# Two moves inside each attention half: the output projection ahead of the last scores on TensorE, one mask ahead of the residual addition on VectorE

## The chip, the cores and the metric

The kernel runs on one core of a Trainium2 chip. The metric is the device time of one execution in microseconds (us), as the median of three runs. A core has five engines with a queue each, all served in order: TensorE (PE in the profile, with its weight loads listed apart as PEld), VectorE (DVE), ScalarE (ACT), GpSimd (POOL) and SyncE (SP). They wait for each other through semaphores only. Matmul results go to PSUM, here two score buffers `S[0]`, `S[1]` and two small ones `X[0]`, `X[1]`.

## The reference

A gated cross-attention layer, followed by a mixture-of-experts layer:

```
qh = split_heads(layernorm(x) @ Wq + bq)        # x: 2 x 1024 x 256, 16 heads of 16
kh, vh = split_heads(ctx @ Wk + bk), split_heads(ctx @ Wv + bv)   # ctx: 2 x 77 x 256
attn = sparsemax(qh @ kh.T * HEAD_DIM**-0.5)    # max(z - tau, 0) with sum 1
x = x + tanh(g_xattn) * (merge(attn @ vh) @ Wo + bo)
x = x + tanh(g_ffn) * experts(layernorm(x))     # top-1 of 8 experts, capacity 384, exact gelu
```

Sparsemax needs, for each row and head, the threshold tau at which the clipped scores sum to one. The kernel finds it by Newton's method.

## The kernel before

**Stages.** Setup and the projection of the queries come first, then the attention loop, then a second layer norm with the router, the dispatch of rows by DMA, eight experts, and the sum. The change lies in the attention loop alone.

**The attention loop.** The 2048 rows are 16 chunks of 128 rows: batch element s (0 or 1) times chunk i (0 to 7). Scores of one chunk fill `S[s]`: ten tiles of 128 columns, split in two pieces that are handled one after the other, n = 0 (4 tiles, 512 columns) and n = 1 (6 tiles, 768 columns). For a chunk the steps are:

- `scores` and `guessed` (TensorE): matmuls of keys and queries, then matmuls that subtract a first guess of tau. With the last matmul of `guessed` for a piece, that piece is released to ScalarE.
- four Newton passes. In pass k: `relu` (ScalarE) clips a piece into `r16`; `mask` (VectorE, passes 2 to 4) marks its positive entries in `msk`; `summed` (TensorE) adds up both per head into `X[s]`; `newton` (VectorE) makes the step, `partsT`, out of the sums; `move` (TensorE) subtracts the step from the scores, piece by piece, which releases the next `relu`.
- the output: `relu` of pass 5, `left_out` (VectorE: masks and the remainders `rlo`), `weighted` and `completed` (TensorE, times the values), `corrected` (VectorE), `turn_out` (TensorE transposes into `X[s]`), `turned_out` (ScalarE copies that to `oT`), `project` (TensorE, two matmuls of 256 columns with `wo`, four in the profile's count since each f32 matmul runs as two), `added` (VectorE, the residual addition into `x1`, out of `X[s]`).

**Halves.** Chunks are pipelined by hand. `halves_of_chunks` (line 412) calls `half(f, i, l, j)` on TensorE, ScalarE and VectorE: a half starts chunk (i, f) with passes 1 and 2, finishes chunk (j, l) of the other batch element with passes 3 and 4, and carries chunk (i-1, f), called prev, to its output. Two halves with no loop come first, then a loop of 7 turns with two halves each (f = 0, then f = 1), then one half without new scores, and a plain end for the last chunk. The order of the calls inside each engine's `half` is that engine's queue order; nothing else sets it.

**The queues around the change**, in the 14 halves of the loop:

- TensorE (lines 1331 to 1379): `turn_out(prev)`, `move(j, 3, 1)`, `scores(i, 2, 4)`, `guessed(i, 0)`, `project(prev)`, `move(j, 3, 0)`, `summed(i, 1, 1)`, `summed(i, 1, 0)`, `summed(j, 4, 1)`, `summed(j, 4, 0)`, `move(i, 1, ..)`, `move(j, 4, 0)`.
- ScalarE (lines 623 to 646): `relu(i, 1, 1)`, `turned_out(prev)`, `relu(j, 4, 1)`, `relu(i, 1, 0)`, `relu(j, 4, 0)`, `relu(i, 2, 1)`, ...
- VectorE (lines 933 to 964): `newton(j, 3)`, `added(prev)`, `mask(j, 4, 1)`, `mask(j, 4, 0)`, `newton(i, 1)`, `newton(j, 4)`, `mask(i, 2, ..)`, ...

**Waits that matter.** `project` waits for the copy of `turned_out`; `added` for the last matmul of `project`; `summed(i, 1, 1)` for `added` (both use `X[f]`); `relu(i, 1, 0)` for the last matmul of `guessed(i, 0)`; `relu(j, 4, 0)` for the last of `move(j, 3, 0)`; `mask(j, 4, 0)` for that relu; `summed(j, 4, 0)` for that mask; `newton(j, 4)` for those sums.

**Names in the profile.** Every accumulating matmul has line 1140 (the helper `acc`): `S<-qT,KB` is `scores`, `S<-eo,nega` is `guessed`, `S<-partsT,nega` is `move`, `X<-r,indq` and `X<-msk,indq` are `summed`. Some buffers lie on others: `r` is the clipped scores, `xl` the corrected output, `hT` the scratch of `newton`, `eo` the guess. `relu` is line 617, `turned_out` 621, `project` 1323, `added` 925, `mask` 865, `newton` 888 to 901 (896 is its step in passes 1 to 3, 901 in pass 4).

Of the kernel before, what the change touches and what calls it, by code (L numbers as in the profile page):

```python
# [113 lines left out]
def flamingo_layer(nc, x_d, ctx_d, gx_d, gf_d, wq_d, bq_d, wk_d, bk_d, wv_d, bv_d, wo_d, bo_d,  # L114
                   rw_d, w1_d, b1_d, w2_d, b2_d, cst_d, sel_d, neg_d, out_d):
    with ExitStack() as ctx:
# [596 lines left out]
        def _(dve):  # L713
# [146 lines left out]
            def mask(i, s, k, n):  # L860


                cols = slice(PIECES[n][0] * P, PIECES[n][1] * P)
                dve.wait_ge(fast.relu[s], fast.ready(i + 1, k, n))
                nc.vector.tensor_scalar(mh[:, s, cols], rh[:, s, cols], 0.0, FLOOR if k <= PASSES else 0.0, ALU.is_gt, ALU.max).then_inc(fast.mask[s], 1)  # L865
# [7 lines left out]
            def left_out(i, s):  # L873
                mask(i, s, PASSES + 1, 0)
                low(i, s, 0)
                low(i, s, 1)
                mask(i, s, PASSES + 1, 1)

            def newton(i, s, k):


                link = links[s]
                link.at(fast.links * i + max(k - 2, 0))
                dve.wait_ge(fast.sum[s], PASSES * i + k)
                lower, upper = slice(0, 2 * Q), slice(2 * Q, 4 * Q)

                def inverted(part):
                    return nc.vector.tensor_scalar(inverse[part, s, :].bitcast(I32), count[s].bitcast(I32), -1.0, float(ONE_OVER), ALU.mult, ALU.add)  # L888

                if k == 1:  # L890
                    by = slope[s][:, bass.ds(i * P, P)]
                else:
                    by = inverse[lower, s, :]
                    link(inverted(lower))
                if k < PASSES:
                    nc.vector.scalar_tensor_tensor(partsT[lower, s, :], total[s], -1.0, by, ALU.add, ALU.mult).then_inc(fast.step[s], 1)
                else:
                    link(inverted(upper))
                    nc.vector.scalar_tensor_tensor(way[lower, s, :], total[s], -1.0, by, ALU.add, ALU.mult)
                    link(nc.vector.scalar_tensor_tensor(scaled[lower, s, :], count[s], -1.0, inverse[upper, s, :], ALU.mult, ALU.mult))  # L900
                    nc.vector.scalar_tensor_tensor(partsT[lower, s, :], scaled[lower, s, :], 2.0, way[lower, s, :], ALU.add, ALU.mult).then_inc(fast.step[s], 1)  # L901

            def corrected(i, s):

                out, moved = (ap.rearrange("p (h e) -> p h e", e=HW) for ap in (X[s][:, OUT_AT:OUT_AT + OW], S[s][:, 0:OW]))
                link = links[s]
                link.at(fast.links * i + PASSES + 1)
                dve.wait_ge(fast.fsum[s], i + 1)
                link(nc.vector.tensor_scalar(cnt[:, s, :].unsqueeze(2), moved[:, :, HD:HW], 1.0, None, ALU.max))
                link(nc.vector.reciprocal(cnt[:, s, :], cnt[:, s, :]))  # L910
                dve.wait_ge(fast.offs[s], i + 1)
                nc.vector.scalar_tensor_tensor(delta[:, s, :].unsqueeze(2), out[:, :, HD:HW], -1.0, cnt[:, s, :].unsqueeze(2),  # L912
                                               ALU.add, ALU.mult).then_inc(fast.delta[s], 1)
                dve.wait_ge(fast.delta[s], i + 1)
                nc.vector.tensor_tensor(shift[:, s].rearrange("p (h d) -> p h d", d=HD), moved[:, :, 0:HD],
                                        delta[:, s, :].unsqueeze(2).to_broadcast([P, H, HD]), ALU.mult).then_inc(fast.mv[s], 1)
                dve.wait_ge(fast.mv[s], i + 2)
                nc.vector.tensor_tensor(exact[:, s].rearrange("p (h d) -> p h d", d=HD), out[:, :, 0:HD],
                                        shift[:, s].rearrange("p (h d) -> p h d", d=HD), ALU.subtract).then_inc(fast.fix[s], 1)
# [8 lines left out]
            def measured(i, s):  # L928
                c = i + CB * s
                dve.wait_ge(fast.x1[s], i + 2)  # L930
                nc.vector.bn_stats(stats[:, bass.ds(c, 1), :].squeeze(1), x1[:, bass.ds(c, 1), :].squeeze(1)).then_inc(s_st, 1)

            def half(f, i, l, j):
                first = i == 0 if isinstance(i, int) else False
                prev = CB - 1 if i is None else i - 1
                if not first:
                    left_out(prev, f)
                if j is not None:
                    mask(j, l, 3, 1)
                    mask(j, l, 3, 0)  # L940
                if not first:
                    corrected(prev, f)
                if j is not None:
                    newton(j, l, 3)
                if not first:
                    added(prev, f)
                if j is not None:
                    mask(j, l, 4, 1)
                    mask(j, l, 4, 0)
                if first and f == 0:  # L950
                    products(3)
                if i is not None:
                    newton(i, f, 1)
                if first and f == 0:
                    guess(3)
                if j is not None:
                    newton(j, l, 4)
                if i is not None:
                    mask(i, f, 2, 1)
                    mask(i, f, 2, 0)  # L960
                if not first:
                    measured(prev, f)
                if i is not None:
                    newton(i, f, 2)
# [170 lines left out]
        def _(pe):  # L1135
# [145 lines left out]
            def move(i, s, k, n):  # L1281
                pe.wait_ge(fast.step[s], PASSES * i + k)
                for p in range(*PIECES[n]):
                    t = TILES[p]
                    last = acc(S[s][:, p * P:(p + 1) * P], nega[:, t * P:(t + 1) * P], partsT[:, s, :], False)
                last.then_inc(fast.score[s], 1)
# [33 lines left out]
            def project(i, s):  # L1320
                pe.wait_ge(fast.oc[s], i + 1)
                for g in range(DH):
                    last = mm(X[s][:, OUT_AT:OUT_AT + D], oT[:, s, g, :], wo[:, g, :], start=g == 0, stop=g == DH - 1)  # L1323
                last.then_inc(fast.y[s], 1)
# [6 lines left out]
            def half(f, i, l, j):  # L1331
                first = i == 0 if isinstance(i, int) else False
                prev = CB - 1 if i is None else i - 1
                if j is not None:
                    move(j, l, 2, 0)
                if not first:
                    rest_of_outputs(prev, f)
                if i is not None:
                    scores(i, f, 4, NT)
                if j is not None:  # L1340
                    summed(j, l, 3, 1)
                    summed(j, l, 3, 0)
                if i is not None:
                    guessed(i, f, 1)
                    scores(i, f, 0, 2)
                if not first:
                    turn_out(prev, f)
                if j is not None:
                    move(j, l, 3, 1)
                if i is not None:  # L1350
                    scores(i, f, 2, 4)
                    guessed(i, f, 0)
                if first and f == 0:
                    spread(3)
                if not first:
                    project(prev, f)
                if j is not None:
                    move(j, l, 3, 0)
                if i is not None:
                    summed(i, f, 1, 1)  # L1360
                    summed(i, f, 1, 0)
                if first and f == 0:
                    variances(3)
                if j is not None:
                    summed(j, l, 4, 1)
                    summed(j, l, 4, 0)
                if i is not None:
                    move(i, f, 1, 1)
                    move(i, f, 1, 0)
                if j is not None:  # L1370
                    move(j, l, 4, 0)
                if i is not None:
                    summed(i, f, 2, 1)
                    summed(i, f, 2, 0)
                if j is not None:
                    move(j, l, 4, 1)
                    weighted(j, l, 0)
                if i is not None:
                    move(i, f, 2, 1)
# [189 lines left out]
```

## Time and profile before

| | |
|---|---|
| median of three runs | 512.94 us (512.65 to 513.52) |
| the profiled execution, own time | 513.24 us |
| its span, first to last instruction | 511.37 us |
| attention halves in the loop | 14, from 86.9 to 261.3 us of the span |
| TensorE / VectorE / ScalarE busy, share of the span | 74% / 60% / 48% |
| mean granted TensorE clock | 0.88 of full |

Times in rows are microseconds from the start of the span. A merged row of a timeline gives the start of the first and the time to the end of the last of its instructions; neighbours overlap, since an engine can begin the next instruction before the one before has ended. What stands in brackets at the end of a row is the idle time ahead of it, and what ended that.

### The profile page before, as it was taken

To read this page: it belongs to the slowest core of one execution; us is meant where nothing else is said; L and a number is where in the kernel's file an instruction comes from. 1 tells how busy PE (TensorE), PEld (TensorE's weight loads), DVE (VectorE), ACT (ScalarE), POOL (GpSimd) and SP (SyncE) were. 2 spreads that over 40 slices of the span, in tenths; PEclk is the share of its full clock that TensorE was granted. 3 is DMA by queue.
4 is the path that set the end of the run, shared out by engine and by line. 5 is a ranking of instruction groups with operands and counts; after the bars stand their busy time and mean duration, and the time that the engine had idled before them with its cause. 6 is when DMAs were issued, how large, how long until landed. Compare 5 with 4: busy or idle time off the path is not lost.

```text
span 511.4 us, 11692 instructions
## 1 busy us (share of the span) xinstructions
PE 380.2 (74%) x4338; PEld 298.1 (58%) x4338; DVE 305.9 (60%) x830; ACT 245.0 (48%) x456; POOL 80.1 (16%) x136
## 2 busy tenths in 40 slices
PE   2998878788888888888863870059999999999400
PEld 1677757666667766677642770037766776676300
DVE  6587556767666676767654655026767666764222
ACT  1126555555555555555521550027777767775200
POOL 5049300000000000000001605700000000000172
PEclk9999998999999999989975555559999999999955
DMA  8990000000000000000000001260634663410145
GB/s 246 365 321 1 1 1 4 1 1 0 0 0 0 0 0 0 0 0 0 0 1 2 0 2 61 103 242 17 211 107 168 223 199 103 170 42 31 42 145 173
DMA packets 26221, 38.14 MB, mean 75 GB/s; under 512 B 1779, under 2 KB 22618, under 8 KB 25943
## 3 DMA queue, kind: packets, MB, share of 16 engines
q1 hardware_dynamic: 23792, 32.87, 19.0%
q0 software_dynamic: 1536, 4.20, 2.5%
q10 hardware_dynamic: 871, 0.78, 0.6%
q8 instruction: 14, 0.23, 0.2%
q14 instruction: 8, 0.07, 0.0%
HBM read 27.35 MB, written 10.49 MB: 74 GB/s over the span
## 4 chain that ended last, share of the span: by engine, by line
PE 50%; DVE 23%; issue 15%; ACT 4%; DMA 3%; POOL 3%; DVEq 1%; ACTq 1%; POOLq 0%
PE S L1140 15%; PE S L1506 7%; PE S L1518 7%; PE X L1140 7%; DVE rlo L871 3%; PE X L1323 3%; DVE hT L888 3%; POOL qT L549 3%; PE S L1208 2%; DVE qT L1103 2%; PE S L1467 2%; ACT hT L699 2%; DMA b1r<-b_dram 2%; DVE x L925 1%; PE X L1460 1%
## 5 line engine op out<-in xcount | busy, mean ns | idle before, releaser
L617 ACT ACTIVATE r<-S 128x768 f16<-128x768 f32 (+1 forms) x160 | 107.4, 703 | 90.2 <-PE S L1140 90.1
L1518 PE MATMUL S<-r,qT 128*128 128x256 f16 x384 | 73.4, 273 | 5.3 <-DVE qT L1103 4.6
L697 ACT ACTIVATE qT<-S,b1e 128x384 f16<-128x384 f32 x64 | 37.2, 581 | 75.3 <-PE S L1506 74.4
L1140 PE MATMUL S<-partsT,nega 128*128 128x128 bf16 x640 | 56.5, 231 | 18.0 <-DVE partsT L901 15.0
L1103 DVE TENSOR_TENSOR qT<-hT,qT 128x384 f16<-128x384 f32 x64 | 35.5, 555 | 50.1 <-ACT hT L699 50.1
L1140 PEld LDWEIGHTS S<-partsT,nega 128*128 128x128 bf16 x640 | 41.5, 103 | 30.3 <-DVE partsT L901 17.7
L1518 PE MATMUL S<-w2l,qT 128*128 128x256 f16 x192 | 52.3, 273 | 0.0
L1518 PEld LDWEIGHTS S<-r,qT 128*128 128x128 f16 x384 | 37.5, 98 | 19.6 <-DVE qT L1103 9.9
L1140 PE MATMUL S<-qT,KB 128*128 (+1 forms) x320 | 46.3, 284 | 0.8 <-issue 0.8
L1506 PE MATMUL S<-xh,KB 128*128 128x384 f16 x128 | 42.5, 332 | 2.1 <-issue 2.1
L1506 PE MATMUL S<-xl,KB 128*128 128x384 f16 x128 | 42.5, 332 | 0.0
L1506 PE MATMUL S<-xh,VB 128*128 128x384 f16 x128 | 42.5, 332 | 0.0
L865 DVE TENSOR_SCALAR msk<-r 128x512 f16<-128x512 f16 (+1 forms) x128 | 37.5, 318 | 7.1 <-ACT r L617 4.7
L1140 PE MATMUL X<-r,indq 128*32 128x128 f16 x640 | 31.4, 225 | 11.7 <-DVE x L925 8.9
L549 POOL DMA_INDIRECT qT<-expert_rows,srci x16 | 15.5, 966 | 156.5 <-DMA expert_rows<-eo 152.0
L1140 PEld LDWEIGHTS S<-qT,KB 128*128 128x128 f32 x320 | 39.4, 192 | 0.9 <-issue 0.9
L699 ACT ACTIVATE hT<-S,b1e 128x384 f32<-128x384 f32 x64 | 36.7, 574 | 0.0
L524 POOL TENSOR_TENSOR rest<-delta 128x16 f32<-128x16 f32 x16 | 3.5, 217 | 203.0 <-DVE delta L912 203.0
L925 DVE SCALAR_TENSOR_TENSOR x<-X,tg,x 128x256 f32 (+1 forms) x16 | 7.7, 484 | 43.9 <-PE X L1323 43.9
L1140 PEld LDWEIGHTS X<-r,indq 128*32 128x32 f16 x640 | 19.6, 96 | 21.7 <-issue 14.0
L1495 PE MATMUL X<-cst,bufr 128*128 128x128 f32 x48 | 7.2, 292 | 29.4 <-issue 29.4
L1140 PE MATMUL X<-msk,indq 128*32 128x128 f16 x480 | 26.3, 228 | 0.0
(182 smaller groups left out, 735.9 us busy)
## 6 DMA issues: line engine op xcount, KB each, us to landing
w<-w_dram SPq DMA_DIRECT2D x16, 1024.0 KB, 9.9
dispatch_rows<-x SPq DMA_DIRECT2D x2, 1536.0 KB, 14.6
bufr<-dispatch_rows SPq DMA_DIRECT2D x8, 384.0 KB, 6.0
expert_rows<-eo SPq DMA_DIRECT2D x8, 384.0 KB, 2.7
x<-x_dram SPq DMA_DIRECT2D x4, 512.0 KB, 11.1
out_dram<-x SPq DMA_DIRECT2D x4, 512.0 KB, 3.4
b2b<-b_dram SPq DMA_DIRECT2D x8, 128.0 KB, 5.2
cst<-cst_dram SPq DMA_DIRECT2D x1, 352.5 KB, 2.8
```

The lines of the kernel that those rows point to most:

```text
L549: gp.indirect_dma_start(out=yg[:, c, :], out_offset=None, in_=eo_d, in_offset=bass.IndirectOffsetOnAxis(ap=srci[:, c:c + 1], axis=0)).then ...
L617: nc.scalar.activation(rh[:, s, a * P:b * P], S[s][:, a * P:b * P], ACT.Relu).then_inc(fast.relu[s], 1)
L697: nc.scalar.activation(hh[:, f, :], bank, ACT.Gelu, bias=b1e[:, s, f:f + 1], scale=1 / WS)
L699: nc.scalar.activation(hT[:, f % 2, :], bank, ACT.Gelu, bias=b1e[:, s, f:f + 1], scale=1 / WS).then_inc(s_ge, 1)
L865: nc.vector.tensor_scalar(mh[:, s, cols], rh[:, s, cols], 0.0, FLOOR if k <= PASSES else 0.0, ALU.is_gt, ALU.max).then_inc(fast.mask[s], 1)
L871: nc.vector.scalar_tensor_tensor(rlo[:, s, cols], S[s][:, cols], 0.0, rh[:, s, cols], ALU.max, ALU.subtract).then_inc(fast.low[s], 1)
L888: return nc.vector.tensor_scalar(inverse[part, s, :].bitcast(I32), count[s].bitcast(I32), -1.0, float(ONE_OVER), ALU.mult, ALU.add)
L1103: nc.vector.tensor_tensor(hl[:, f, :], hT[:, f % 2, :], hh[:, f, :], ALU.subtract).then_inc(s_hl, 1)
L1140: return mm(out, lhsT, rhs, start=first, stop=True, skip_group_check=True)
L1323: last = mm(X[s][:, OUT_AT:OUT_AT + D], oT[:, s, g, :], wo[:, g, :], start=g == 0, stop=g == DH - 1)
L1506: last = mm(S[0][:, (f % 2) * 512:(f % 2) * 512 + CAP], w1_part(w, s, k, f), r[:, s, k, :], start=n == 0, stop=n == len(products) - 1)
L1518: last = mm(S[1][:, 512 * t:512 * t + D], h[:, f, t * P:(t + 1) * P], w2_part(w, s, f), start=f == 0 and n == 0, stop=f == FT - 1 and n == 2)
```

## The change

In the `half` of TensorE, `project(prev, f)` moves up by two calls (and by `spread(3)`, which is only called in the first half, where there is no `project`). In the `half` of VectorE, `mask(j, l, 4, 1)` moves ahead of `added(prev, f)`. ScalarE's `half` is untouched, and no work is added or removed.

```diff
@@ VectorE, half @@
                 if j is not None:
                     newton(j, l, 3)
+                if j is not None:
+                    mask(j, l, 4, 1)
                 if not first:
                     added(prev, f)
                 if j is not None:
-                    mask(j, l, 4, 1)
                     mask(j, l, 4, 0)
@@ TensorE, half @@
                 if j is not None:
                     move(j, l, 3, 1)
+                if not first:
+                    project(prev, f)
                 if i is not None:
                     scores(i, f, 2, 4)
                     guessed(i, f, 0)
                 if first and f == 0:
                     spread(3)
-                if not first:
-                    project(prev, f)
                 if j is not None:
                     move(j, l, 3, 0)
```

TensorE's queue in a half of the loop, before, from `turn_out` to the first sums (line 1317 is `turn_out`, 1323 `project`, the rest as named above):

```order
L1317 MATMUL X<-cst,xl 128x128 x2
L1282 REGISTER_ALU
L1140 MATMUL S<-partsT,nega 128x128 x6
L1140 MATMUL S<-qT,KB 128x128 x2
L1140 MATMUL S<-eo,nega 128x128 x4
L1323 MATMUL X<-wo,oT 128x256 x2
L1140 MATMUL S<-partsT,nega 128x128 x4
L1265 ISA
L1140 MATMUL X<-r,indq 32x128 x6
```

The same place after the change, where each line number is one higher:

```order
L1318 MATMUL X<-cst,xl 128x128 x2
L1283 REGISTER_ALU
L1141 MATMUL S<-partsT,nega 128x128 x6
L1324 MATMUL X<-wo,oT 128x256 x2
L1141 MATMUL S<-qT,KB 128x128 x2
L1141 MATMUL S<-eo,nega 128x128 x4
L1141 MATMUL S<-partsT,nega 128x128 x4
L1266 ISA
L1141 MATMUL X<-r,indq 32x128 x6
```

The projection now stands right behind `move(j, 3, 1)`, and two score tiles and four guess matmuls stand behind it.

VectorE's queue in the first half of a turn of the loop, as a difference (line 896 is the step of `newton(j, 3)`, 925 `added`, 865 `mask`; 864 computes the count that a mask waits for):

```order
 L896 SCALAR_TENSOR_TENSOR partsT<-X,hT 64x128
+L864 REGISTER_ALU
+L865 TENSOR_SCALAR msk<-r 128x768
 L925 ISA
 L925 SCALAR_TENSOR_TENSOR x<-X,tg,x 128x256
-L864 REGISTER_ALU
-L865 TENSOR_SCALAR msk<-r 128x768
 L864 REGISTER_ALU
 L865 TENSOR_SCALAR msk<-r 128x512
```

The wide mask of pass 4 has changed places with the residual addition; the narrow one stays behind both.

## Rows read from the trace of the kernel before

**Rows 1.** Line 925, the residual addition: count, durations, starts, forms.

```profile
L925 DVE SCALAR_TENSOR_TENSOR x<-X,tg,x x16: 483/484/486, 86.9 to 273.4; 128x256 f32 x14, 128x256 f32<-128x256 f32 x2
```

**Rows 2.** Windows, addition to addition: length, PE, PEld, DVE, ACT, POOL, clock, DMA.

```profile
124.20:136.80 12.60, 10.46 (x186) 8.60 (x186) 8.63 (x28) 6.93 (x11) 0.44 (x2) 1.00 0.00 0
...
149.10:161.95 12.85, 11.22 (x186) 9.72 (x186) 8.63 (x28) 6.96 (x11) 0.44 (x2) 0.87 0.00 0
```

**Rows 3.** The chain that ended last, one half: start, us, what.

```profile
173.05 0.93 PE X L1323 x4
...
174.25 0.50 DVE x L925
...
175.80 0.30 DVE hT L888
```

**Rows 4.** Timeline of TensorE there: start, us, engine, line, operation, operands, count.

```profile
172.16 0.66 PE L1140 MATMUL S<-qT,KB 128*128 x4
172.66 0.39 PE L1140 MATMUL S<-eo,nega 128*128 x4
172.89 1.08 PE L1323 MATMUL X<-wo,oT 128*128 128x256 f32 x4
173.81 0.39 PE L1140 MATMUL S<-partsT,nega 128*128 128x128 bf16 x4
174.88 0.46 PE L1140 MATMUL X<-r,indq 128*32 128x128 f16 x10 [0.69 <-DVE x L925]
```

**Rows 5.** Timeline of ScalarE in the same half.

```profile
171.31 0.81 ACT L617 ACTIVATE r<-S 128x768 f16<-128x768 f32 x1 [2.71 <-PE S L1140]
172.03 0.37 ACT L621 COPY oT<-X 128x256 f32<-128x256 f32 x1
172.37 1.32 ACT L617 ACTIVATE r<-S 128x768 f16<-128x768 f32 x2
174.23 0.60 ACT L617 ACTIVATE r<-S 128x512 f16<-128x512 f32 x1 [0.55 <-PE S L1140]
```

**Rows 6.** Timeline of VectorE in the same half.

```profile
175.48 0.28 DVE L896 SCALAR_TENSOR_TENSOR partsT<-X,r 64x128 bf16<-64x128 f32 x1 [0.28 <-PE X L1140]
```

**Rows 7.** Timeline of the half before that one, f = 0.

```profile
159.83 0.37 ACT L621 COPY oT<-X 128x256 f32<-128x256 f32 x1
159.97 0.66 PE L1140 MATMUL S<-qT,KB 128*128 x4
160.47 0.39 PE L1140 MATMUL S<-eo,nega 128*128 x4
...
162.35 0.61 DVE L865 TENSOR_SCALAR msk<-r 128x768 f16<-128x768 f16 x2
...
163.17 0.23 PE L1140 MATMUL X<-r,indq 128*32 128x128 f16 x2
163.18 0.28 DVE L896 SCALAR_TENSOR_TENSOR partsT<-X,scale 64x128 bf16<-64x128 f32 x1 [0.22 <-PE X L1140]
...
163.51 0.62 DVE L888 TENSOR_SCALAR hT<-X 64x128 int32<-64x128 int32 x2
163.52 0.73 PE L1140 MATMUL S<-partsT,nega 128*128 128x128 bf16 x10
```

**Rows 8.** Timeline of the halves after the loop, without new scores.

```profile
261.66 0.60 ACT L617 ACTIVATE r<-S 128x512 f16<-128x512 f32 x1 [1.38 <-PE S L1140]
...
262.29 0.30 DVE L865 TENSOR_SCALAR msk<-r 128x512 f16<-128x512 f16 x1 [0.25 <-ACT r L617]
...
262.73 0.23 PE L1140 MATMUL X<-r,indq 128*32 128x128 f16 x2 [0.20 <-DVE msk L865]
...
263.07 0.62 DVE L888 TENSOR_SCALAR hT<-X 64x128 int32<-64x128 int32 x2 [0.49 <-PE X L1140]
...
270.90 0.37 ACT L621 COPY oT<-X 128x256 f32<-128x256 f32 x1 [4.22 <-PE X L1317]
271.33 2.08 PE L1323 MATMUL X<-wo,oT 128*128 128x256 f32 x4 [0.46 <-ACT oT L621]
```

## The prediction, made before the change had run

> **What bounds the kernel now.** I read the chain of work that ended last first, then the timelines of the three engines around one projection, then windows from addition to addition. No engine is full in the attention loop: of a half of 12.60 us TensorE works 10.46, VectorE 8.63 and ScalarE 6.93 [rows 2]. What sets the time is a chain that hands over from engine to engine. Here it runs projection, residual addition, first step of pass 4's `newton` [rows 3]; from there it goes on through the last step of that `newton`, the moves and sums of pass 2 and the output of the chunk back to the next projection. So a half ends later by what its slowest path to `newton(j, 4)` (line 888) grows. There are 14 such halves: 14 of the additions have the loop's form, and the other two stand behind it, where no scores are left for the projection to pass [rows 1].
>
> The two waits that the change goes for are in sight: the residual addition starts only when the projection, which has two score tiles and four guess matmuls ahead of it, is done, and TensorE then stands still for 0.69 us until the addition has freed `X` [rows 4]. What the chain doesn't show is the second path into the same `newton`: `guessed(i, 0)` releases `relu(i, 1, 0)`, behind which `relu(j, 4, 0)` is queued, then `mask(j, 4, 0)`, then the last sums of pass 4. Today `relu(i, 1, 0)` is out of the way early: the pair with `relu(j, 4, 1)` starts at 172.37 and takes 1.32, so it ends at 173.69, and ScalarE then idles 0.55 until `move(j, 3, 0)` lets `relu(j, 4, 0)` go at 174.23 [rows 5].
>
> **The change on TensorE.** Take the half of rows 4 to 6 (f = 1).
> The projection needs the copy of `turned_out`, which ends at 172.03 + 0.37 = 172.40 [rows 5]. Where nothing else is queued ahead of it, it starts 0.06 after the copy: 270.90 + 0.37 = 271.27, then 271.33 [rows 8]. So it starts at 172.46 in place of 172.89, 0.43 earlier. But TensorE has finished issuing `move(j, 3, 1)` at 172.16, where the scores start now [rows 4]. Until 172.46 it stands still with runnable scores behind the waiting projection: 0.30 lost in the queue.
> The projection keeps TensorE for 173.81 - 172.89 = 0.92 [rows 4]. So the last guess matmul, which ends at 172.66 + 0.39 = 173.05, ends 0.30 + 0.92 = 1.22 later, at 174.27; `move(j, 3, 0)` ends 0.30 later.
>
> **What that does to ScalarE.** A relu starts 0.03 after the matmul that releases it (173.81 + 0.39 = 174.20, then 174.23 [rows 4, 5]). `relu(i, 1, 0)` thus starts at 174.30. `relu(j, 4, 0)`, behind it in the queue and of the same 512 columns, is ready but has to wait for it. Each takes 0.60, and two in a row overlap by 0.09 (0.81 + 0.60 against 1.32 [rows 5]), so both are done at 174.30 + 1.11 = 175.41. Before, `relu(j, 4, 0)` was done at 174.83.
>
> **From there to newton.** The mask of that relu, the sums and `newton(j, 4)` follow one another. The half behind the loop shows this path when ScalarE is what is late: relu end 261.66 + 0.60 = 262.26, `newton` at 263.07, 0.81 later [rows 8]. So line 888 starts at 175.41 + 0.81 = 176.22, where it started at 175.80 [rows 3]: 0.42 later. VectorE itself would be free: the narrow mask ends about 175.74 (0.03 and 0.30 after the relu, as in rows 8), `newton(i, 1)` of 0.28 [rows 6] about 176.02.
> The half with f = 0 by the same steps: copy end 159.83 + 0.37 = 160.20, projection from 160.26, slot free at 159.97, stall 0.29; last guess 160.47 + 0.39 + 0.29 + 0.92 = 162.07; both relus done at 162.10 + 1.11 = 163.21; newton at 164.02 in place of 163.51: 0.51 later [rows 7].
> All of it lies on the path, since line 888 leads on without a gap. A turn of two halves grows by 0.93, seven turns by **6.5 us**.
>
> **The bounds of it.** The hop from mask to sums is the loosest link. In rows 8 it is 0.14 (262.29 + 0.30, then 262.73). A step of `newton` reaches TensorE in 0.06 (163.18 + 0.28, then 163.52), and in the loop the narrow mask is followed by its sums after 0.21 (162.96, then 163.17) [rows 7]. I take 0.14, since there TensorE was seen waiting for just this mask; with 0.06 the sum is 14 x 0.08 = 1.1 less, with 0.21 it is 1.0 more: 5.4 to 7.5.
>
> **The addition and the mask.** The addition starts 174.25 - 172.89 = 1.36 after the projection, so at 173.82 instead of 174.25, and the sums of pass 1 can begin 0.43 earlier. That gain is real but leads nowhere: `summed(i, 1, 0)` now waits for `relu(i, 1, 0)` (174.90), and `newton(i, 1)` is queued behind the narrow mask, which waits for the late relu. The wide mask ahead of the addition waits for a relu that ends at 172.37 + 0.81 = 173.18 and takes 0.35 (two of them 0.61 in rows 7, the narrow one 0.30), so it is done by 173.6, before 173.82. It costs nothing while that relu comes no more than 0.2 later, and brings nothing, since the next thing on VectorE's path is the narrow mask at 175.44. In the half behind the loop TensorE's order stays, and the narrow mask waits for its relu in any case [rows 8]: nothing. GpSimd, SyncE and the DMAs are not passed by either move.
>
> **The sum.** The profiled execution took 513.24 us, 0.30 over the median. 513.24 + 6.5 = 519.7, as a median 519.4; by the bounds 518.3 to 520.4.
>
> **Rivals.**
> *The addition's lead carries through (faster).* The profile's chain names projection and addition and neither of the two relus. If 0.43 arrives, 14 x 0.43 = 6.0 is gained: 506.9. The Trainium skill, Perfetto Trace Analysis, section Optimization Strategy, says to look for the gaps on the engine that matters, find what they wait for and make that start sooner; by that rule the 0.69 us gap is the one to close. It decides at one point: the narrow mask must be done by 175.48 - 0.43 = 175.05, so its relu by 174.7; I have 175.41. An error of 0.7 in five durations that are read off rows is unlikely. Chance 0.05.
> *It cancels.* Loss and gain within 0.07 per half, so within 1.0 us (0.2%, about what a measurement can tell from no change): 512.9. It needs most of that same error. Chance 0.03.
> *Only the stall is paid.* If the later relus find slack that I don't see, what remains is the 0.30 and 0.29 in which TensorE stands still with work queued: 14 x 0.295 = 4.1, so 517.0. For it speaks that TensorE has other idle time in a half; against it, that this lies behind `newton(j, 4)`. Chance 0.14.
> *More of the loop at TensorE's lower clock.* One half of rows 2 had a mean granted clock of 0.87, so part of it at 1.2 in place of 2.4 GHz; it took 12.85 where its like took 12.60, 0.25 more. What came before that fall was a stretch with TensorE's waits for the addition and for `newton`; the change makes this waiting longer. If each of the 14 halves had such a stretch, that is 14 x 0.25 = 3.5 on top: from 520.4 up to 519.4 + 3.5 = 522.9, and 523.2 with half of the upper bound's 0.5 added. The Trainium skill, TensorE: Matmul & The Clock Gate, section A second HAM failure mode: psum-queue depth-cycling, tells of a kernel whose short idle gaps between groups of matmuls made the clock go back and forth; rows 2 agree in that a half without long gaps fell to the lower clock. Chance 0.18.
>
> **How the numbers follow.** My own case has 0.57, and 0.03 are left for anything slower than 523.2. The range of 517.0 to 523.2 takes in my case, most of the stall-only case and the clock case: about 0.85; without the stall-only case it would be 0.75. Faster by over 0.2%: 0.05; within 0.2%: 0.03; slower: 0.92.
>
> **What would show it.** In the profile after: TensorE idle about 0.3 ahead of line 1323, put down to the copy of line 621, in all 14 halves; line 925 about 1.36 after the projection's start, as now; `relu(i, 1, 0)` and `relu(j, 4, 0)` as a pair with no gap behind the guesses; the narrow mask apart from the wide one and some 0.7 us after the addition; line 888 waiting for line 1140; each half about 0.4 to 0.5 longer than its like before. It is wrong if line 888 comes at the same distance from the projection's start as now, or if windows with a granted clock of 1.00 have the old lengths.

## The result, and the profile after

The change makes the kernel slower: a median of 516.67 us (513.5 to 518.9 in 14 runs) against 512.38 us for the kernel before beside it (507.0 to 515.8 in 14 runs). The ratio is 1.0101, with an interval of 1.0073 to 1.013, so 5.2 us with 3.7 to 6.7; the two medians by themselves lie 4.3 apart. I had forecast 6.5 us on 512.94, so 519.4, with 517.0 to 523.2. The way was right and the size too large; on its own the median lies 0.3 under the range's low end, in a session in which the kernel before was 0.6 faster than when I predicted.

The profiled execution after took 518.62 us, its span 516.8. Shares of the page's chain, by engine and by line ("issue" is time in which an engine waited for nothing that the profile shows), first before, then after:

```profile
PE 50%; DVE 23%; issue 15%; ACT 4%; DMA 3%; POOL 3%; DVEq 1%; ACTq 1%; POOLq 0%
PE S L1140 15%; PE S L1506 7%; PE S L1518 7%; PE X L1140 7%; DVE rlo L871 3%; PE X L1323 3%; DVE hT L888 3%; POOL qT L549 3%; PE S L1208 2%; DVE qT L1103 2%; PE S L1467 2%; ACT hT L699 2%; DMA b1r<-b_dram 2%; DVE x L925 1%; PE X L1460 1%
```

```profile
PE 46%; DVE 22%; issue 15%; ACT 8%; DMA 3%; POOL 3%; DVEq 1%; ACTq 1%; POOLq 0%
PE S L1141 12%; PE S L1507 7%; PE S L1519 7%; PE X L1141 5%; ACT r L617 5%; PE X L1324 4%; DVE rlo L871 3%; DVE hT L888 3%; PE S L1209 3%; POOL qT L549 3%; DVE qT L1104 2%; PE S L1468 2%; DVE msk L865 2%; ACT hT L699 2%; DMA b1r<-b_dram 1%
```

ScalarE's share of the chain went from 4% to 8%; line 617, the relu, is among its lines now, and the residual addition of line 925, 1% before, is no longer among the lines listed.

One half with f = 1, in the chain that ended last (start, us, what); it answers to [rows 3]:

```profile
149.71 0.29 ACT oT L621
...
150.04 1.13 PE X L1324 x4
151.17 0.68 PE S L1141 x8
...
151.92 0.45 issue
152.37 0.60 ACT r L617
...
153.00 0.31 DVE msk L865
...
153.34 0.33 PE X L1141 x8
...
153.69 0.30 DVE hT L888
```

This is the second path that the prediction set against the first: copy, projection, scores and guesses, two relus, narrow mask, sums, line 888. TensorE's timeline there, answering to [rows 4]:

```profile
150.04 1.13 PE L1324 MATMUL X<-wo,oT 128*128 128x256 f32 x4
151.01 0.61 PE L1141 MATMUL S<-qT,KB 128*128 x4
151.46 0.39 PE L1141 MATMUL S<-eo,nega 128*128 x4
```

ScalarE's, answering to [rows 5], with the next pair:

```profile
149.62 0.37 ACT L621 COPY oT<-X 128x256 f32<-128x256 f32 x1
149.95 0.81 ACT L617 ACTIVATE r<-S 128x768 f16<-128x768 f32 x1
151.88 1.08 ACT L617 ACTIVATE r<-S 128x512 f16<-128x512 f32 x2 [1.12 <-PE S L1141]
154.12 1.30 ACT L617 ACTIVATE r<-S 128x768 f16<-128x768 f32 x2 [1.16 <-PE S L1141]
```

And VectorE's, answering to [rows 6]:

```profile
150.79 0.36 DVE L865 TENSOR_SCALAR msk<-r 128x768 f16<-128x768 f16 x1 [1.71 <-ACT r L617]
151.45 0.48 DVE L925 SCALAR_TENSOR_TENSOR x<-X,tg,x 128x256 f32 x1 [0.30 <-PE X L1324]
153.00 0.30 DVE L865 TENSOR_SCALAR msk<-r 128x512 f16<-128x512 f16 x1 [1.06 <-ACT r L617]
153.20 0.28 DVE L896 SCALAR_TENSOR_TENSOR partsT<-X,r 64x128 bf16<-64x128 f32 x1
153.69 0.62 DVE L888 TENSOR_SCALAR hT<-X 64x128 int32<-64x128 int32 x2 [0.21 <-PE X L1141]
...
155.18 0.56 DVE L865 TENSOR_SCALAR msk<-r 128x768 f16<-128x768 f16 x2
```

Count from the copy's end, 149.99 here and 172.40 before. The projection starts at 0.05 (before 0.49), the addition at 1.46 (1.85): both moved up as intended. Pass 4's narrow relu ends at 2.97 (2.43), line 888 starts at 3.70 (3.40 here; 3.31 in the half of [rows 7]). What the waits add up to between 87 and 262 us (who waited for whom: us in total, times, longest):

```profile
DVE msk L865 <- ACT r L617: 39.5, 28, 1.7
...
PEld X L1324 <- ACT oT L621: 3.9, 13, 0.3
```

**How halves are measured from here on.** From one copy of line 621 to the next, since all that is before the copy in a half is alike in both kernels. ScalarE's copies, two neighbouring halves of the kernel before without a fall of the clock:

```profile
109.78 0.37 ACT L621 COPY oT<-X 128x256 f32<-128x256 f32 x1
...
121.98 0.37 ACT L621 COPY oT<-X 128x256 f32<-128x256 f32 x1
...
134.68 0.37 ACT L621 COPY oT<-X 128x256 f32<-128x256 f32 x1
```

12.20 and 12.70 us (after the half with f = 0, then f = 1). After the change:

```profile
111.78 0.37 ACT L621 COPY oT<-X 128x256 f32<-128x256 f32 x1
...
124.27 0.37 ACT L621 COPY oT<-X 128x256 f32<-128x256 f32 x1
...
137.13 0.37 ACT L621 COPY oT<-X 128x256 f32<-128x256 f32 x1
```

12.49 and 12.86: a turn of 24.90 has become 25.35. That is 0.45 more, and in seven turns 3.2 us. I had forecast 0.93 and 6.5.

### The profile page after: what moved, and what is told of

Same layout as the page of the kernel before. It is cut to its first block, busy times and chain, and to the rows that moved or that the text cites. A ratio compares the mean times of both kernels' runs of the same rounds, so it can differ in the third digit from the quotient of the medians.

```text
span 516.8 us, 11692 instructions
## 1 busy us (share of the span) xinstructions
PE 386.3 (75%) x4338; PEld 301.2 (58%) x4338; DVE 305.3 (59%) x830; ACT 244.2 (47%) x456; POOL 79.8 (15%) x136
## 4 chain that ended last, share of the span: by engine, by line
PE 46%; DVE 22%; issue 15%; ACT 8%; DMA 3%; POOL 3%; DVEq 1%; ACTq 1%; POOLq 0%
PE S L1141 12%; PE S L1507 7%; PE S L1519 7%; PE X L1141 5%; ACT r L617 5%; PE X L1324 4%; DVE rlo L871 3%; DVE hT L888 3%; PE S L1209 3%; POOL qT L549 3%; DVE qT L1104 2%; PE S L1468 2%; DVE msk L865 2%; ACT hT L699 2%; DMA b1r<-b_dram 1%
## 5 line engine op out<-in xcount | busy, mean ns | idle before, releaser
L1141 PEld LDWEIGHTS S<-qT,KB 128*128 128x128 f32 x320 | 41.5, 196 | 1.6 <-issue 0.9
L1141 PE MATMUL X<-r,indq 128*32 128x128 f16 x640 | 34.9, 226 | 8.6 <-DVE msk L865 5.0
L888 DVE TENSOR_SCALAR hT<-X 64x128 int32<-64x128 int32 x64 | 18.8, 293 | 12.6 <-PE X L1141 11.4
```

The costliest lines, as they stand in the source:

```text
L1141: return mm(out, lhsT, rhs, start=first, stop=True, skip_group_check=True)
```

## The experiments

Six programs besides the two, and six more runs of the two. Each ratio is to the kernel before, run beside it; four of the further runs are single ones, for their traces. The expectations say "late relus" for the account that the trace above suggests: the guesses end later, so the two relus behind them do, and line 888 with them.

**Which of the two moves.** First TensorE's alone:

```diff
+                if not first:
+                    project(prev, f)      # behind move(j, l, 3, 1), as in the change
...
-                if not first:
-                    project(prev, f)
```

> TensorE's move alone, VectorE's order as before. Theory (late relus): the whole loss is TensorE's; undisturbed halves, addition to addition, of 12.59 and 12.76 us as with both moves (before 12.30 and 12.59), so 7 x 0.45 = 3.2 us slower in the loop. Rival (the mask in VectorE's queue matters): halves between those of before and of the changed kernel, or longer than the latter, by up to the 0.35 us of the wide mask.

517.78 us, ratio 1.0102 (1.0064 to 1.0139). The copies come at 135.28, 147.77 and 160.63, so halves of 12.49 and 12.86, as with both moves (the expectation counts from addition to addition, 12.59 and 12.76, the same 25.35 for a turn). Then VectorE's alone:

```diff
+                if j is not None:
+                    mask(j, l, 4, 1)
                 if not first:
                     added(prev, f)
                 if j is not None:
-                    mask(j, l, 4, 1)
```

> VectorE's move alone, TensorE's order as before. Theory (late relus): nothing; undisturbed halves of 12.30 and 12.59 us within 0.02. Rival (the mask in VectorE's queue matters): a half changes by 0.06 or more, the time by which the narrow mask can start earlier in the halves with f = 1 (2.46 in place of 2.51 us after the copy's end).

513.10 us, ratio 1.0029 (0.9996 to 1.0062), and the copies at 110.02, 122.22 and 134.92 (12.20 and 12.70) as before. The mask's move is worth nothing; the projection's is the whole loss.

**Is it TensorE's stall, or the projection ahead of the guesses?** Here the two score tiles go first again and fill the time of the copy (the edit is against the changed kernel):

```diff
+                if i is not None:
+                    scores(i, f, 2, 4)
                 if not first:
                     project(prev, f)
                 if i is not None:
-                    scores(i, f, 2, 4)
                     guessed(i, f, 0)
```

> As the changed kernel, but the two score tiles go ahead of the projection again and only the guesses stay behind it, so that TensorE has work while the copy runs. Theory (late relus, of which 0.3 us is TensorE standing still): the guesses end 0.29 us earlier than in the changed kernel, line 888 about 3.41 us after the copy's end (3.70 in the changed kernel, 3.32 and 3.39 before), and a turn of two halves 0.1 shorter than before to 0.1 longer, in all -0.9 to +0.7 us against the kernel before. Rival (what costs is the 0.92 us of the projection ahead of the guesses): three quarters of the loss stay, 0.34 per turn, 2.4 us slower than before.

511.77 us, ratio 1.0009 (0.9977 to 1.004). TensorE, then the copies:

```profile
107.42 0.66 PE L1141 MATMUL S<-qT,KB 128*128 x4
107.92 1.03 PE L1324 MATMUL X<-wo,oT 128*128 128x256 f32 x4
108.78 0.39 PE L1141 MATMUL S<-eo,nega 128*128 x4
```

```profile
107.28 0.37 ACT L621 COPY oT<-X 128x256 f32<-128x256 f32 x1
...
119.43 0.37 ACT L621 COPY oT<-X 128x256 f32<-128x256 f32 x1
...
131.96 0.37 ACT L621 COPY oT<-X 128x256 f32<-128x256 f32 x1
```

The projection starts 0.27 behind the copy's end, right behind the score tiles; TensorE doesn't stand still ahead of it, and the guesses end 0.34 sooner than in the changed kernel. Halves of 12.15 and 12.53, 0.34 and 0.33 shorter than there: with the stall gone the loss is gone, and a turn is 0.22 shorter than before, more than I expected. So the 0.3 us by which the stall delays the guesses decides here; 0.92 us of projection ahead of them is not what costs. Where the 0.22 comes from is told below, at pass 2.

**Is it the relus that carry the stall?** The changed kernel with two calls swapped on ScalarE alone:

```diff
                 if j is not None:
                     relu(j, l, 4, 1)
+                    relu(j, l, 4, 0)
                 if i is not None:
                     relu(i, f, 1, 0)
...
-                if j is not None:
-                    relu(j, l, 4, 0)
```

> The changed kernel with two relus of ScalarE in the other order: pass 4's narrow one ahead of pass 1's narrow one; TensorE's order stays. Theory (the relu pair behind the guesses is the path, and pass 1's newton is the later one into pass 2): pass 4's relu is done 0.26 us sooner, at 2.71 after the copy's end, but pass 1's 0.73 later at 3.21, its sums and its newton (3.69 in place of 3.22) follow, and the sums of pass 4 are queued behind those; halves, copy end to copy end, of 12.9 and 13.3 us (changed kernel 12.49 and 12.86, before 12.20 and 12.70), 9 us slower than before. Rival (what costs is TensorE standing still ahead of the projection, 0.29 each): halves as in the changed kernel.

524.67 us, ratio 1.0263 (1.022 to 1.0306). VectorE in the half of the first copy below (lines 895 and 887 here are 896 and 888 elsewhere), then the copies:

```profile
114.33 0.29 DVE L864 TENSOR_SCALAR msk<-r 128x512 f16<-128x512 f16 x1 [0.90 <-ACT r L617]
115.28 0.28 DVE L895 SCALAR_TENSOR_TENSOR partsT<-X,scale 64x128 bf16<-64x128 f32 x1 [0.66 <-PE X L1140]
115.62 0.62 DVE L887 TENSOR_SCALAR hT<-X 64x128 int32<-64x128 int32 x2
```

```profile
111.21 0.37 ACT L621 COPY oT<-X 128x256 f32<-128x256 f32 x1
...
124.13 0.37 ACT L621 COPY oT<-X 128x256 f32<-128x256 f32 x1
...
137.44 0.37 ACT L621 COPY oT<-X 128x256 f32<-128x256 f32 x1
```

12.92 and 13.31, as worked out. TensorE's queue is the changed kernel's, stall included, yet a turn has lost 1.33 us in place of 0.45. The stall alone doesn't set the loss: the two relus behind the guesses are on the path, and the order in which they get through counts.

**Where did half of the forecast go?** The kernel before, with a copy that delays line 888 and nothing else directly:

```diff
                 if j is not None:
+                    nc.vector.tensor_copy(way[2 * Q:4 * Q, l, :], cst[2 * Q:4 * Q, 0:P])
                     newton(j, l, 4)
```

> The kernel before with one copy of 64 x 128 f32 added on VectorE ahead of pass 4's newton, behind pass 1's; its result is not used. It makes line 888 later by its own length d, some 0.15 to 0.3 us, and nothing else directly. My prediction's step (line 888 leads on without a gap): each half longer by d, 14 d in all, 2.1 to 4.2 us. Rival (pass 1's newton, its moves and relus reach pass 2 later than line 888 does, with 0.09 us to spare for f = 0 and 0.14 for f = 1): halves longer by d - 0.09 and d - 0.14, so 7 x (2d - 0.23), 0.5 to 2.6 us.

514.02 us, ratio 1.0033 (0.9998 to 1.0068), too coarse by itself. VectorE in a half with f = 1, then the copies:

```profile
179.82 0.28 DVE L896 SCALAR_TENSOR_TENSOR partsT<-X,r 64x128 bf16<-64x128 f32 x1 [0.28 <-PE X L1141]
180.14 0.22 DVE L957 COPY hT<-cst 64x128 f32<-64x128 f32 x1
180.38 0.62 DVE L888 TENSOR_SCALAR hT<-X 64x128 int32<-64x128 int32 x2
```

```profile
176.37 0.37 ACT L621 COPY oT<-X 128x256 f32<-128x256 f32 x1
...
189.15 0.37 ACT L621 COPY oT<-X 128x256 f32<-128x256 f32 x1
...
201.46 0.37 ACT L621 COPY oT<-X 128x256 f32<-128x256 f32 x1
```

Line 888 starts 0.28 behind the end of line 896, where it was 0.04 before, so d = 0.24; the half, 12.78, is only 0.08 longer. For f = 0, d is 0.20 and the half 0.11 longer (12.31). A turn grows by 0.19, not by 0.44. So line 888 is not the only path into pass 2. The kernel before shows the other, ScalarE first and then VectorE:

```profile
176.37 1.30 ACT L617 ACTIVATE r<-S 128x768 f16<-128x768 f32 x2 [1.54 <-PE S L1140]
```

```profile
177.08 0.28 DVE L901 SCALAR_TENSOR_TENSOR partsT<-hT 64x128 bf16<-64x128 f32 x1
177.29 0.71 DVE L865 TENSOR_SCALAR msk<-r 128x768 f16<-128x768 f16 x2
```

Pass 2's relus end at 176.37 + 1.30 = 177.67, and its two masks take 0.71 together, since the second waits for the second relu. After the change the relus end at 154.12 + 1.30 = 155.42, in time for the second mask, and the pair takes 0.56. Those relus hang on `newton(i, 1)`, line 896, which the change delays less than line 888 (3.08 to 3.21 after the copy's end, against 3.40 to 3.70).

That second mask of pass 2 is where the paths meet. From its end to the next copy's end, a half without a fall of the clock takes 6.70 to 6.77 us for f = 0 and 7.10 to 7.11 for f = 1, from the loop's second turn on, in both kernels and all six other programs; only its own end moves (f = 1, after the copy's end: 5.60 before, 5.75 after, 5.67 with line 888 delayed, 6.20 with the relus swapped). It also explains the 0.22 us gained with the score tiles ahead of the projection, here for f = 1 (copy's end 119.80):

```profile
123.60 1.30 ACT L617 ACTIVATE r<-S 128x768 f16<-128x768 f32 x2 [1.16 <-PE S L1141]
124.66 0.57 DVE L865 TENSOR_SCALAR msk<-r 128x768 f16<-128x768 f16 x2
```

The relus of pass 2 end at 5.10 there, where the kernel before had 5.27, and the mask at 5.43: 0.17 sooner, as the half is. Line 888 starts at 3.37, hardly sooner than before (3.40).

**A try for a faster one.** Only the first part of the edit is shown. TensorE: both moves of pass 3, one score tile, projection, the other tile, guesses, then the sums of pass 4 ahead of those of pass 1; ScalarE as in the last swap; both masks of pass 4 ahead of the addition.

```diff
                     move(j, l, 3, 1)
+                    move(j, l, 3, 0)
+                if i is not None:
+                    scores(i, f, 2, 3)
                 if not first:
                     project(prev, f)
                 if i is not None:
-                    scores(i, f, 2, 4)
+                    scores(i, f, 3, 4)
                     guessed(i, f, 0)
...
```

> A try for a faster one, by the theory: TensorE moves both pieces of pass 3 first, then one score tile (so that it doesn't stand still during the copy), projection, second score tile and guesses; ScalarE takes pass 4's narrow relu ahead of pass 1's, VectorE both masks of pass 4 ahead of the addition, TensorE the sums of pass 4 ahead of those of pass 1. Theory (late relus): guesses end at 1.79 after the copy's end, pass 1's relu at 2.42, its newton at 2.91 (before 2.98 and 3.08), pass 4's newton right behind it; halves of 12.13 and 12.53 us, 1.7 us faster than before in the loop. Rival (the projection ahead of any guess costs): halves longer than 12.20 and 12.70.

511.46 us, ratio 0.9975 (0.9944 to 1.0005); copies at 110.20, 122.29 and 134.77, so 12.09 and 12.48, a little better than expected. A turn is 0.33 shorter than before, 2.3 us in seven. The halves show it; the timing can't tell it from no change.

**The 2 us between loop and clock on the wall.** The loop gives 3.2 us, the ratio 5.2. Both programs were timed again:

> The changed kernel once more. Its undisturbed halves make the loop 3.2 us longer than before, a ratio of 1.0062; the first comparison gave 1.0101 (1.0073 to 1.013). Theory (the loop is all): ratio near 1.006, with 1.010 within the noise between chips and days. Rival (something outside the undisturbed halves costs 2 us more, such as more stretches at TensorE's lower clock): ratio of 1.010 again, and more such stretches in the trace.

> The kernel before, timed against itself: how far the ratio of two equal programs strays. Expected 1.000, within 0.003; a ratio outside that would mean that differences of 2 us can't be read from these times.

The changed kernel: 516.83 us, ratio 1.0113 (1.0065 to 1.016). The kernel before against itself: 512.62 us, 1.0014 (0.9986 to 1.0042), within the 0.003 that I expected. The loop's 1.0062 lies just under both intervals of the changed kernel, so the theory that the loop is all fails; but the medians of the changed kernel lie only 4.3 and 3.9 us above those of the kernel before beside it, so what is missing may be nearer to 1 us than to 2. Then traces for the stretch behind the loop:

> The changed kernel, for its trace: time between the copy's end in the loop's last half and in the last chunk, two halves without new scores. In three traces of the changed program (both moves, or the projection's alone) it was 24.1 us, each with a stretch at TensorE's lower clock about 11.3 us after the loop's last copy and the lasting fall 18.2 us after it; in three of the program before (one with the mask's move) 24.0, 22.7 and 22.5. Theory (the fall of the clock belongs to the changed program): 24.1 again. Rival (chance): 22.5 to 24.1 like the kernel before.

> The same again, a further trace of the changed kernel. Theory: 24.1 us for the two halves behind the loop. Rival: anything from 22.5 to 24.1.

> The kernel before, for its trace, the same stretch. Theory: 22.5 to 24.0 us, with a mean of about 23, since the lasting fall of the clock comes at no fixed place there. Rival: as in the changed kernel.

> The same again, a further trace of the kernel before. Theory: 22.5 to 24.0 us. Rival: as in the changed kernel.

22.70 and 24.10 us for the changed kernel, 22.69 and 23.95 for the kernel before, with times of 516.59, 514.33, 514.96 and 514.67. The theory of a fall of the clock that belongs to the changed program falls with the first of them. Five traces each way (the program with the projection's move alone counts as changed, that with the mask's alone as before), means in us:

| from the first copy in the loop | order before | changed | difference |
|---|---|---|---|
| 13 halves, to its last copy | 162.4 (162.0 to 163.0) | 165.5 (165.1 to 165.7) | 3.1 |
| two halves behind it, to the last copy | 23.2 (22.5 to 24.0) | 23.8 (22.7 to 24.1) | 0.6 |
| from there to the end | 240.0 (239.8 to 240.3) | 240.3 (240.1 to 240.5) | 0.3 |

4.0 in all, inside the interval of 3.7 to 6.7. Of the second line, 0.16 is the loop's last half (11.53 to 11.69 where no fall of the clock touches it). The last chunk's half behind it took 11.00 in one trace of either order, with a granted clock of 0.72 both times; 11.16 and 11.20 at 0.71 and 0.70 in two of the order before; and 12.22 to 12.42 at 0.64 in two of the order before and four of the changed. So the rest of that line goes with when the clock falls; whether the change makes the early fall more likely, five traces can't tell. The last line stays open: the ranges nearly touch, and I have no cause for it.

## Why the prediction was right or wrong

**The projection's start and the stall: right.** 0.05 to 0.06 after the copy where I had 0.06, in each half of the loop; TensorE's wait ahead of line 1324 is 0.3 at most, 13 of them listed for 3.9 us from 87 us on, behind the first of the 14.

**Guesses and relus: right.** The guesses end 1.81 after the projection's start (150.04, then 151.46 + 0.39) as I had worked out; the two relus are done at 2.97 after the copy's end, where I had 3.01.

**From the relu to line 888: mis-sized.** The step "I take 0.14, since there TensorE was seen waiting for just this mask" took the hop from mask to sums from a half outside the loop. Inside it is 0.04: the mask's row ends at 153.30, the chain has the sums at 153.34. The low bound of 0.06, taken from a step of `newton`, was the better price. With the 0.04 by which the relus were done sooner, line 888 comes 0.30 and 0.38 later, not 0.42 and 0.51: 0.68 for a turn in place of 0.93, 4.8 us in place of 6.5. The sign "some 0.7 us after the addition" doesn't follow from my own steps: the narrow mask at 175.44 and the addition's end at 174.30 are 1.14 apart, and 1.07 was measured (151.93 to 153.00).

**"All of it lies on the path, since line 888 leads on without a gap": wrong.** This is the step that failed. There was no gap in the chain because the chain shows one releaser at each point; beside line 888 the second mask of pass 2 waited for a relu that `newton(i, 1)` releases, and that path was the later one in the kernel before. It took up 0.23 of the 0.68, and left 0.45 for a turn, 3.2 us: the halves grew by 0.29 and 0.16, where I had said 0.4 to 0.5 each. The delayed line 888 shows the same: 0.44 added, 0.19 paid. I had worked out that `newton(i, 1)` would come no later than line 888, and stopped there; I should have followed it to the mask of pass 2.

**The mask: right.** Nothing either way, as its move alone shows.

**The range.** That 512.94 times 1.0101, 518.1, lies inside it owes something to luck. The low end of 517.0 came from the stall-only case, which is not what happened, and the ratio holds up to 2 us that the loop doesn't show and that no term of mine stood for. The loop's 3.2 us alone would give 516.1. The high end is not tight either: the working of 523.2 speaks of 0.5 for the upper bound, where 7.5 against 6.5 is 1.0; nothing hangs on that.

**Rivals.** The addition's lead did not carry through: it starts 0.4 earlier in every half, TensorE's 0.69 us gap of [rows 4] is no longer put down to it, and the kernel is slower. The Trainium skill, Perfetto Trace Analysis, section Optimization Strategy, says to find the gaps on the engine to be improved and to make what they wait for start sooner, which here points at that gap. These runs show that the gap can go and the half still grow, when what is moved out of its way releases another engine's queue. The stall-only case gave 4.1 us, near what was found, but that is chance: it fits the halves with f = 0 (0.29 longer) and not those with f = 1 (0.16 in place of 0.30), and with the relus swapped the stall stays and the loss is three times as large. More time at the lower clock: not here. The granted clock over the 13 halves is 0.98 before and after, here in the first trace of each; in the other four it is 0.97 to 0.99 before and 0.98 after:

```profile
85.15:247.29 162.14, 137.01 (x2420) 113.70 (x2420) 111.87 (x351) 90.41 (x144) 5.70 (x26) 0.98 0.00 0
```

```profile
86.74:252.34 165.60, 140.96 (x2418) 114.60 (x2418) 112.02 (x351) 90.08 (x145) 5.64 (x26) 0.98 0.00 0
```

## What to carry to other kernels

Moving work up in an in-order queue can cost twice if it is not ready there: its own wait, and the delay of whatever it passed. Here the wait of 0.3 us made the loss, and the delay by the projection's own 0.92 did not; so for each passed instruction, follow what it releases on the other engines to the point where the paths meet again. A chain of waits shows one releaser at each point: before a delay is counted in full, look for the second-latest arrival at every place where an instruction needs two things. Filling the wait with the piece of work that is short enough (here two score tiles during a copy of 0.37 us) kept the gain of the earlier projection without the loss, 0.22 us a turn by the halves, though the kernel's time (1.0009) doesn't show it.

## What the runs showed that I had not expected

The lower clock can come back half after half. With the relus swapped, the six halves from 164 to 245 us each had a stretch at the lower clock, though TensorE was busy for most of the time; a window over them, 0.4 to 0.6 us off at either end (length, PE, PEld, DVE, ACT, POOL, clock):

```profile
164.60:244.80 80.20, 68.69 (x1113) 58.09 (x1112) 52.99 (x162) 40.77 (x65) 2.64 (x12) 0.87 0.00 0
```

Granted clock 0.87 there. Those halves took 13.41 to 13.62 us where undisturbed ones take 12.92 and 13.31, so up to 0.6 each; I had priced such a stretch at 0.25. The Trainium skill, TensorE: Matmul & The Clock Gate, section A second HAM failure mode: psum-queue depth-cycling, tells of a clock that goes back and forth in a kernel with frequent short idle gaps; this program does so, and TensorE idles 4.66 us in an undisturbed turn of it. The changed kernel, where that is 3.89, had two halves with such a stretch in each of its five traces, of up to 13.21 us. That the idle time is the cause is not shown.

And the time up to the loop's first copy, which neither move can touch, lay between 80.5 and 87.6 us in traces of the kernel before. That is more than the whole difference, and it is why the halves, which agree to 0.04 us from the loop's second turn on where no fall of the clock touches them, tell these kernels apart better than their times.
